# Q, K and V by one level of Strassen, with the memory's denominators by columns

**Trace summary.** How to read it: one execution, slowest core, us unless ns; L and a number is a source line. 1 busy time by engine, 2 the same in 40 slices (tenths; PEclk the granted TensorE clock), 3 DMA queues, 4 the chain that set the end, 5 groups by cost and what they waited for, 6 DMA issues and landing times.

```text
span 3048.3 us, 45116 instructions; the slowest of 8 cores (3021.1 to 3048.3 us)
## 1 busy us (share of the span) xinstructions
PE 2993.2 (98%) x14704; PEld 1454.3 (48%) x14704; DVE 1748.6 (57%) x2540; ACT 1025.2 (34%) x1861; POOL 966.6 (32%) x992
## 2 busy tenths in 40 slices
PE   8989999999999999999999999999998999999998
PEld 3444444444444444444455555555554444444443
DVE  5556664636364645535288888888887343323332
ACT  3334431222222221212166666666664111101110
POOL 0000022121212121121146667656767332223221
PEclk8899999999999999999999999999999999999999
DMA  7777833132323232212442333223324322222101
GB/s 209 200 222 198 239 110 113 65 109 70 107 69 108 71 109 80 90 59 67 155 141 70 108 101 133 76 90 119 117 93 127 99 83 77 77 80 76 52 18 49
DMA packets 102646, 322.91 MB, mean 106 GB/s; under 512 B 14864, under 2 KB 16144, under 8 KB 96016
## 3 DMA queue, kind: packets, MB, share of 16 engines
q1 hardware_dynamic: 73360, 227.73, 24.4%
q0 software_dynamic: 29056, 92.30, 8.9%
HBM read 210.93 MB, written 109.05 MB: 105 GB/s over the span
## 4 chain that ended last, share of the span: by engine, by line
PE 95%; DVE 1%; issue 1%; POOL 1%; DMA 0%; ACT 0%; SPq 0%; DVEq 0%; ACTq 0%; POOLq 0%
PE pb L765 33%; PE pb L1046 11%; PE pb L515 11%; PE pb L1083 11%; PE pb L1317 11%; PE pb L1337 11%; PE pb L736 3%; PE pb L1063 1%; PE pb L1105 1%; PE pb L743 1%; PE pb L1096 1%; POOL ssac L1390 1%; DVE pring L1011 1%; DMA w1f<-w 0%; PE pb L1026 0%
## 5 line engine op out<-in xcount | busy, mean ns | idle before, releaser
L765 PE MATMUL pb<-ln,ra 128*128 128x512 bf16 x2560 | 644.4, 380 | 0.0
L1124 POOL TENSOR_TENSOR psr<-psr,sring 128x512 f32<-128x512 f32 (+3 forms) x288 | 351.4, 1220 | 206.5 <-ACT sring L948 196.2
L682 DVE TENSOR_TENSOR qst<-pb,qst 128x512 bf16<-128x512 f32 x192 | 132.7, 691 | 484.9 <-ACT qst L632 336.7
L765 PEld LDWEIGHTS pb<-ln,ra 128*128 128x128 bf16 x2560 | 251.2, 98 | 310.9 <-issue 21.0
L515 PE MATMUL pb<-w2hl,w1hl 128*128 128x512 bf16 x1536 | 359.6, 401 | 21.1 <-DVE w2hl L437 20.4
L632 ACT CAST qst<-pb 128x512 bf16<-128x512 f32 x192 | 112.6, 586 | 687.6 <-PE pb L765 687.6
L765 PE MATMUL pb<-rb,ln 128*128 128x512 bf16 x1536 | 332.8, 379 | 0.0
L1011 DVE TENSOR_TENSOR pring<-sring,pring 128x512 bf16<-128x512 f32 (+1 forms) x320 | 319.9, 1000 | 0.0
L798 POOL DMA_DIRECT2D qk_s<-qst x128 | 88.1, 688 | 654.9 <-DVE qst L682 654.9
L1337 PE MATMUL pb<-ln,rb 128*128 128x512 bf16 x1344 | 293.5, 379 | 0.0
L515 PEld LDWEIGHTS pb<-w2hl,w1hl 128*128 128x128 bf16 x1536 | 156.2, 102 | 223.6 <-issue 103.7
(11 more groups left out here) (120 smaller groups left out, 3710.4 us busy)
## 6 DMA issues: line engine op xcount, KB each, us to landing
w1f<-w SPq DMA_DIRECT2D x64, 512.0 KB, 4.0
qk_s<-qst POOLq DMA_DIRECT2D x128, 256.0 KB, 2.5
w2f<-w2t SPq DMA_DIRECT2D x64, 256.0 KB, 4.4
xnat<-x SPq DMA_DIRECT2D x32, 512.0 KB, 4.3
xT<-xt SPq DMA_DIRECT2D x64, 256.0 KB, 8.1
am_s<-amb POOLq DMA_DIRECT2D x64, 256.0 KB, 4.0
v_s<-qst POOLq DMA_DIRECT2D x128, 128.0 KB, 2.4
ra<-qk_s SPq DMA_DIRECT2D x16, 1024.0 KB, 12.0
```

Of the source, the lines that this page charges most:

```text
L765: inst = e.matmul(pb[T % 4][:], st_, mv_, start=(c == 0 and p == 0), stop=(c == NCH - 1 and p == 2))
L1124: e.tensor_tensor(ps[:, c0:512], ps[:, c0:512], sl(g, c0), op=OP.add).then_inc(pool_sum, 1)
```

**Timings so far.**

| what | before |
|---|---|
| median of three runs | 3026.48 us (3022.42 to 3028.54) |
| the profiled execution: its own time | 3049.88 us |
| the profiled execution: span of the slowest core (core 6) | 3048.3 us |
| TensorE (PE) busy | 2993.2 us, 98% |
| VectorE (DVE) busy | 1748.6 us, 57% |
| ScalarE (ACT) busy | 1025.2 us, 34% |
| GpSimd (POOL) busy | 966.6 us, 32% |
| chain that ended last, by engine | PE 95% |
| mean busy share of the DMA engines, 0 to 100 us / 100 to 500 us / 500 to 900 us | 0.74 / 0.61 / 0.29 |

**Reference program.**

```python
h = _layernorm(x)                                   # x: 16 x 2048 x 1024, fp32
q, k, v = split(h @ Wq.T), split(h @ Wk.T), split(h @ Wv.T)   # 4 heads of 256
p = softmax(where(causal, q @ k.T, min))
attn = p @ v
sq = elu(q) + 1.0
A_mem = (sq @ mem) / (sq @ z + 1e-06)
out = sigmoid(betas) * A_mem + (1.0 - sigmoid(betas)) * attn
x = x + (out @ Wo.T + bo)
h = _layernorm(x)
x = x + ((h @ W1[g].T + b1[g]) @ W2[g].T + b2[g])   # no activation between; one g per core
```

**Change tried.** The weights and the rows are cut into 2 x 2 quarters, and Q, K and V are computed by seven products of half size instead of eight. Two blocks of 512 rows form a pair (`p`, four pairs); a pair has 84 tiles of 12 matmuls: seven products for each of four groups of Q, four of K and four of V. Sums of quarters are formed on GpSimd and split by ScalarE (high) and VectorE (low). The weight sums of V and of the first group of Q are formed in the setup, those of the other groups during the first pair; they are stored to DRAM and loaded again for each later pair. ScalarE copies, and VectorE adds, the products from PSUM into partial outputs in SBUF; the low parts of Q, K and of `elu(q) + 1` move from VectorE to GpSimd. A denominator is now formed as four columns, inverted on 4 columns, and spread by four more matmuls. Two blocks of rows, not one, are normalised in the setup, their loads are one per step, and the statistics of later pairs are taken at eight spaced tiles. The split of Wo moves from the setup into the second pair. The core of the diff:

```diff
+    NP = NBLK // 2
+    NTL = 84 * NP
+    PROD = (1, 2, 3, 6, 5, 4, 7)
+    A_SUM = {1: ((0, 0), (1, 1), OP.add), 2: ((1, 0), (1, 1), OP.add),
+             3: ((0, 0), None, None), 6: ((1, 0), (0, 0), OP.subtract),
+             5: ((0, 0), (0, 1), OP.add), 4: ((1, 1), None, None),
+             7: ((0, 1), (1, 1), OP.subtract)}
+    B_SUM = {1: ((0, 0), (1, 1), OP.add), 2: ((0, 0), None, None),
+             3: ((0, 1), (1, 1), OP.subtract), 6: ((0, 0), (0, 1), OP.add),
+             5: ((1, 1), None, None), 4: ((1, 0), (0, 0), OP.subtract),
+             7: ((1, 0), (1, 1), OP.add)}
+    COPIES = ((0, 3), (2,), (1,), (), (), (), ())
+    ADDS = ((), ((3, OP.subtract),), ((3, OP.add),), ((3, OP.add),),
+            ((1, OP.add), (0, OP.subtract)), ((2, OP.add), (0, OP.add)),
+            ((0, OP.add),))
+    DONE = (None, None, None, 3, 1, 2, 0)
+    ORDER = (3, 1, 2, 0)
...
+    def tile_at(T):
+        q = T % 84
+        if q < 56:
+            return q // 28, q // 7 % 4, q % 7
+        return 2, (q - 56) % 4, (q - 56) // 4
...
+    def set_sum(e, st, i):
+        v = sum_no(st, i)
+        if v is None:
+            return
+        op = (B_SUM[PROD[i // 4]] if st[0] == "X" else A_SUM[PROD[i]])[2]
+        raw_ready(e, st)
+        if v >= 4:
+            e.wait_ge(dve_cl, lo_of_sum[v - 4])
+        e.tensor_tensor(shaped(st, tmp[v % 4][:]), quarter(st, i, 0),
+                        quarter(st, i, 1), op=op).then_inc(pool_cs, 1)
+    def set_src(e, st, i):
+        v = sum_no(st, i)
+        if v is None:
+            raw_ready(e, st)
+            return quarter(st, i, 0)
+        e.wait_ge(pool_cs, v + 1)
+        return shaped(st, tmp[v % 4][:])
+    def set_hi(e, st, i):
+        src = set_src(e, st, i)
+        target_free(e, st, i)
+        e.copy(shaped(st, target(st, i, 0)), src).then_inc(act_ch, 1)
+    def set_lo(e, st, i):
+        src = set_src(e, st, i)
+        e.wait_ge(act_ch, BASE[st] + i + 1)
+        e.tensor_tensor(shaped(st, target(st, i, 1)), src,
+                        shaped(st, target(st, i, 0)), op=OP.subtract
+                        ).then_inc(dve_cl, 1)
...
-    def ln_hi(e, m, c, lnt):
-        e.wait_ge(dve_ln, 8 * m + c + 1)
-        if m >= 2:
-            e.wait_ge(pe_qkv, 24 * (m - 1))
-        e.copy(lnt[:, c * 512:c * 512 + 512],
-               xT[:, c * 512:c * 512 + 512]).then_inc(act_lnh, 1)
-    def ln_lo(e, m, c, lnt):
-        e.wait_ge(act_lnh, 8 * m + c + 1)
-        e.tensor_tensor(lnt[:, 4096 + c * 512:4096 + c * 512 + 512],
-                        xT[:, c * 512:c * 512 + 512],
-                        lnt[:, c * 512:c * 512 + 512],
-                        op=OP.subtract).then_inc(dve_lnl, 1)
...
+            if n in (4, 14, 24, 34):
+                load_raw(e, ("V", n // 10))
+            if n == 44:
+                load_raw(e, ("W", 0))
...
-            if n == 34:
-                load_xt(e, 0)
-        load_xt(e, 1)
+            if 24 <= n < 40:
+                load_xt(e, (n - 24) // 8, n % 8)
+        load_raw(e, ("W", 1))
...
-            k = w_at(n)
-            if k >= 0:
-                e.wait_ge(act_wsh, k + 1)
-                if k < 24:
-                    rh, oh = wsl(k // 8, 0, k % 8)
-                    rl, ol = wsl(k // 8, 1, k % 8)
-                    e.tensor_tensor(rl[:, ol:ol + 1024], wsin[:],
-                                    rh[:, oh:oh + 1024],
-                                    op=OP.subtract).then_inc(dve_wsl, 1)
...
-            if 40 <= n < 56 and n % 2 == 0:
-                ln_sub(e, 0, (n - 40) // 2, ln0)
-            if 42 <= n < 58 and n % 2 == 0:
-                ln_lo(e, 0, (n - 42) // 2, ln0)
+            if 38 <= n < 54:
+                ln_chunk(e, (n - 38) // 8, (n - 38) % 8)
...
+        for n in range(2 * NI):
+            if n == 33:
+                store_m(e, 0)
+            for st, i in items_at(n):
+                set_sum(e, st, i)
+            for st, i in items_at(n - 1):
+                if st[0] != "X":
+                    store_item(e, st, i)
...
+            k = tile_at(T - 4)[2]
+            if COPIES[k]:
+                e.wait_ge(act_c, CA[T - 4])
+            if ADDS[k]:
+                e.wait_ge(dve_c, CD[T - 4])
...
+    def mem_at(T):
+        if T < 0:
+            return None
+        p, q = T // 84, T % 84
+        if 7 <= q < 35 and q % 7 in (2, 5):
+            return 8 * p + 2 * (q // 7 - 1) + (q % 7) // 5
+        return None
...
+    RAW_AT = (3, 3, 4, 4, 5, 5, 6)
+    def raw_items(T, lag):
+        out = []
+        for g in range(1, 8):
+            for k in range(7):
+                if T == 7 * (g - 1) + RAW_AT[k] + lag:
+                    out.append((("W", g), k))
+        return out
+    def row_items(T, lag):
+        T -= lag
+        if T < 0:
+            return []
+        p, q = T // 84, T % 84
+        if q >= 56 and p + 1 < NP:
+            return [(("X", p + 1), q - 56)]
+        return []
+    STAT_AT = (9, 11, 13, 15, 17, 19, 21, 23)
...
+                for r in COPIES[k]:
...
+                    e.copy(part(T, r)[:], pb[T % 4][:]).then_inc(act_c, 1)
...
+                e.copy(qs(O, 0), src[:]).then_inc(act_hi, 1)
...
-            e.reciprocal(denb[:], denb[:]).then_inc(dve_rz, 1)
-            e.wait_ge(dve_rz, a + 1)
...
+                e.tensor_scalar(dcz[:, 0:4], pb[6][:, 0:4], 1e-6, None,
+                                op0=OP.add).then_inc(dve_dz, 1)
+                e.wait_ge(dve_dz, a + 1)
+                e.reciprocal(dcz[:, 4:8], dcz[:, 0:4]).then_inc(dve_rz, 1)
...
+                for r, op in ADDS[k]:
+                    src = (0, 2, 1, 0)[r]
+                    e.wait_ge(act_c, CA[T - step * (k - src)])
+                    if CD[T - step] > 0:
+                        e.wait_ge(dve_c, CD[T - step])
+                    e.tensor_tensor(part(T, r)[:], part(T, r)[:], pb[T % 4][:],
+                                    op=op).then_inc(dve_c, 1)
...
+                if 36 <= q < 44:
+                    ln_chunk(e, m, q - 36)
+                if 44 <= q < 52:
+                    ln_chunk(e, m + 1, q - 44)
...
-            e.matmul(pb[6][:], onesf[:], zb[h % 2][:], start=True,
-                     stop=True).then_inc(pe_am, 1)
...
+            for t in range(4):
+                inst = e.matmul(pb[6][:, t:t + 1],
+                                zb[n][:, t * 128:t * 128 + 128],
+                                onesf[:, 0:1], start=True, stop=True)
+            inst.then_inc(pe_am, 1)
...
+            for c in range(4):
+                for s_ in range(3):
+                    xo = k * 4096 + c * 512
+                    if w < 2:
+                        wo = wgroup(p, g) + k * 1024 + c * 128
+                        wo += (s_ // 2) * 512
+                        xo += (s_ % 2) * 2048
+                        st_, mv_ = wq[:, wo:wo + 128], xq[:, xo:xo + 512]
+                    else:
+                        a_, i_ = wvalue(p, k)
+                        wo = a_ * 8192 + i_ * 4096 + c * 1024
+                        wo += (s_ % 2) * 512
+                        xo += (s_ // 2) * 2048 + j * 128
+                        st_, mv_ = xq[:, xo:xo + 128], wq[:, wo:wo + 512]
+                    inst = e.matmul(pb[T % 4][:], st_, mv_,
+                                    start=(c == 0 and s_ == 0),
+                                    stop=(c == 3 and s_ == 2))
+            inst.then_inc(pe_qkv, 1)
+            a = mem_at(T)
+            if a is not None:
+                a_mem(a)
+            a = mem_at(T - 1)
+            if a is not None:
+                e.wait_ge(dve_rz, a + 1)
+                for t in range(4):
+                    inst = e.matmul(pb[6][:, t * 128:t * 128 + 128],
+                                    dcz[:, 4 + t:5 + t].broadcast_to(
+                                        [128, 128]),
+                                    idnf[:], start=True, stop=True)
+                inst.then_inc(pe_rz, 1)
...
+                e.tensor_tensor(qs(O, 1), part(T - 1, r)[:], qs(O, 0),
+                                op=OP.subtract).then_inc(pool_lo, 1)
...
+                e.tensor_tensor(t[:, 512:1024], sqf[u % 2][:], t[:, 0:512],
+                                op=OP.subtract).then_inc(pool_sql, 1)
```

More of the change, by code:

```diff
@@ L111, in _build_nc @@
     ld_w2 = [sem(f"ld_w2_{i}") for i in range(2)]
-    ld_ws = sem("ld_ws")
+    ld_wv = sem("ld_wv")
+    ld_wo1 = sem("ld_wo1")
+    act_woh = sem("act_woh")
+    dve_wol = sem("dve_wol")
+    pool_cs = sem("pool_cs")
+    act_ch = sem("act_ch")
+    dve_cl = sem("dve_cl")
+    st_wc = [sem(f"st_wc{i}") for i in range(2)]
+    ld_wg = [sem(f"ld_wg{i}") for i in range(8)]
+    ld_vk = [sem(f"ld_vk{i}") for i in range(7)]
     ld_xn = sem("ld_xn")
@@ L136, in _build_nc @@
     dve_be = sem("dve_be")
-    ld_xt = sem("ld_xt")
+    ld_xt = [sem(f"ld_xt{i}") for i in range(2)]
     dve_xc = sem("dve_xc")
     dve_ln = sem("dve_ln")
-    act_lnh = sem("act_lnh")
-    dve_lnl = sem("dve_lnl")
     pe_qkv = sem("pe_qkv")
```

(231 more changed lines are left out.)

522 lines of the change are left out of this document (279 added, 243 removed).

**After the run.** Slower: a run takes 1.9% more time than it did.

The changed kernel is slower: 3085.43 us (median of four; 3078.39 us is the lowest and the profiled execution's own time) against 3024.45 us before, measured beside it, a ratio of 1.0193 (95% interval 1.0166 to 1.0221). One of its four executions ran in a slower state of the chip (3375.9 us) and does not enter the ratio; the other three lasted 3078 to 3089 us, about 58 us more than before.

The account below looks back on a forecast made before the run. The prediction took TensorE to bound the kernel from the end of the setup to the attention. Its sum was 3026 - 124 + 52 - 12 + 25 = 2967 us, with a range of 2920 to 3015 us.

Parts of the forecast that it names:

- Fewer matmuls, -124 us: TensorE, setup's end to attention: 4,608 matmuls become 4,032; the 576 that go, at 0.216 us each, save 124 us.
- Denominators, +52 us: Each of 32 denominators: four column matmuls (1.6 us) and four broadcasts (0.89 us), 2.5 instead of 0.86 us, adding 52 us.
- Setup, -12 us, for loads spread over more steps: Mid-setup, TensorE stands still some 28 us; spreading row and w1f loads and loading fewer weights there returns about 12 us.
- Stalls, +25 us: First pair of blocks: weight sums bring GpSimd and VectorE near TensorE's pace; 25 us for that and the hand-overs.
- The way to slower that the prediction named, 3097 us: VectorE's SBUF subtractions stretch 0.68 to 1.0 us beside GpSimd; 336 tiles wait 0.4 us more, +130 us; slower's chance 0.11.

**Why the prediction was wrong.**

The prediction was 2967 us, faster; measured were 3085 us. The main cause is shown by leaving work out: with the weight sums of the first pair gone, together with their loads, splits and stores, the kernel took 0.990 of the time before (3002 us), and the first pair fell from 342 to 266 us. This work, done while TensorE runs tiles of 2.6 us, costs more than the rest of the change gains.

- **Fewer matmuls, -124 us.** This step held. Tiles of 12 matmuls that nothing delays take 2.59 us, and 28 tiles of V take 72.5 us.
- **Denominators, +52 us.** The direction was right, the size double. The four columns take 0.79 us, not the 1.6 us that was forecast. With 0.89 us for the spreading that is 1.68 instead of 0.86 us, 32 times, or +26 us. The forecast was read from eight such matmuls that took 3.14 us at the end of the setup, at a granted clock of 0.57 and after TensorE had stood idle for 4.9 us; in the same execution the same eight took 1.92 us on core 5 at a clock of 1.00, the upper of its two levels (2.4 GHz), and 3.54 us on core 0 at 0.50, the lower (1.2 GHz).
- **Setup, -12 us, for loads spread over more steps.** This did not come. On core 0 TensorE stood idle for 25 us of the setup before and after (367.30 - 342.32 and 370.70 - 345.59 us busy), and on none of the six cores with whole records was the idle time under 24 us afterwards. The expected gain was read from a standstill of 28 us on core 6; on core 5 of the same execution the chain holds only one load of feed-forward weights there, 9.69 us, without the queue of row loads ahead of it. On core 6 the setup did end 16 us earlier than before, but not by this: TensorE's idle time was 26.1 us before and 27.7 us after, while it was busy for 364 us at a granted clock of 0.92 before and for 346 us at 0.99 after. After the change other waits stand in the middle of the setup: a store of new weights of 8.27 us and a load of 12.86 us.
- **Stalls, +25 us: the step that failed.** At the pace of its undelayed groups of seven tiles a pair would take 259 us, and on core 5 the four pairs exceeded it by 82, 23, 18 and 12 us, 135 us. Waits of 0.8 us that stand even in the undelayed groups with the memory add 13 us, so the term was 148 and not 25 us. With -124 and +26 us that gives 50 us; the projections of this core grew by 49 us. The prediction named the right place, the first pair, but sized it by comparing engines' loads with TensorE's pace ("come near"). The loads do fit: even in the first pair GpSimd is busy for 195 and VectorE for 230 of 342 us. Busy sums leave out the order of the work and what one engine's work does to another's. Within one tile ScalarE waits for a sum that GpSimd makes behind a low part and stores that themselves wait for ScalarE, a round trip of 6.8 us in a tile of 2.6 us. TensorE then waits less for the weights (1.8 us in the first pair) than for the low part of `elu(q) + 1`, which the change had moved to GpSimd (28.1 us). Moving the sums to the front of GpSimd's tile, with the same work, took 27 us off the pair and about 1.0% off the time. Cutting the sums to 16 columns in their old place also took off 27 us; that shortens the round trip and VectorE's operations alike, and no run parts the two. Both together took off 54 us on that core (46 to 54 us on four cores), level with the kernel before (ratio 1.0017, 0.997 to 1.0064). Raw loads cut to an eighth took off 14 us. What is left, 21 to 33 us of loads, splits and stores, was not parted.
- **The clock was no term of the sum.** Some 21 of the 76 us of the first pair are not waiting but longer matmuls: TensorE was busy for 279.8 us at a granted clock of 0.90 and for 258.7 us at 0.99 with the sums gone. So the waits cost more here than their own length; within the pair the stretches with holes had a clock of 0.81 to 0.93, the one without had 1.00.
- **The way to slower that the prediction named, 3097 us.** It came near in time, by luck in its sum, and named a mechanism that the trace shows: a split on VectorE of 0.69 us lasted 2.00 us beside GpSimd's addition. But it spread the cost over all 336 tiles at 0.4 us each, and that is not what happened. Most groups without weight sums and away from the boundaries of the pairs run at their undelayed 18.1 us, or 27.7 us with the memory; the largest part of the loss, 82 us, sits in the seven groups whose weight sums are formed in the first pair.
- **Left open.** Moving the low part of `elu(q) + 1` back to VectorE, which would take TensorE's longest wait out of GpSimd's queue, was not tried. The first group of each later pair loses 11 us. Cutting the weight load that runs beside it from 1,792 to 256 KB changed nothing; VectorE is busy throughout it, and what would relieve it was not tried. The second and the third pair lose another 11 and 7 us in their groups with the memory, which were not followed. Attention, which was not changed, became 10.5 us shorter on core 0. There the granted clock was 0.98 before and 0.99 after, and over all cores of both traces attention is shorter at a higher clock: 847 us on the two cores with 0.980, 838 us on the one with 0.989, 830 us on the two with 1.000. Why the clock differed is open.

**What to carry to other kernels.**

When a change moves work to engines that have time, compare more than their busy sums with the pace of the critical engine: write down, for one tile, the round trip between the engines, in the order in which each queue issues it. If a consumer stands in the same tile as a producer that is last in its queue, the trip can set the pace though the load fits; putting the producer first cost nothing here and won back 27 of 76 us. Arithmetic on GpSimd was paid for on VectorE too, where VectorE's operands all lie in SBUF. And before a price is taken from a row, read the granted clock of that row.

**What the runs showed of the hardware.**

VectorE's time for one and the same operation varied threefold with what GpSimd did (0.69 to 2.00 us, and 4.04 us at a boundary), while additions with one operand in PSUM stayed at 0.68 us, beside GpSimd's arithmetic and without it. Small fp32 matmuls of one column that follow each other closely cost 0.20 us each (0.79 us for four) at a granted clock near 1; eight of them took 1.92 us at a clock of 1.00, 3.14 us at 0.57 and 3.54 us at 0.50.
